# Values of the second attention in fp32, four heads in the column quarters of TensorE's array

## The chip, the cores and the metric

One core of one Trainium2 chip runs the whole program once. The metric is the device time of that core in microseconds. Three runs of the kernel before took 1970.2, 1972.2 and 1976.1 us, median 1972.2 us.

## What is computed

Input is x of 8 batches of 512 tokens with 128 channels. Two layers follow each other: attention and a gated feed-forward part. The change is in the second layer's attention, of which this is the core (16 heads of 8 channels):

```
q = heads(xn @ Wq + bq);  k = heads(xn @ Wk + bk);  v = heads(xn @ Wv + bv)
scores = q.k + rel_q + rel_k          # relative positions, both sides
probs = softmax(scores / sqrt(8))
ctx = probs @ v                       # 512 x 512 by 512 x 8, per batch and head
out = layernorm(ctx @ Wo + bo + xn)
```

## The kernel before, in words

All matmul operands of this attention are split in two fp16 parts, high and low, so that the result is near fp32.

`l1_prepare` normalises x, projects q, k and v in 8 chunks of 512 tokens and writes all to memory: q and k in two layouts each, v in rows. For v, DVE adds the bias (line 954), ACT makes the high part in fp16 (line 904), DVE the low part (line 958), and SP writes a row of 16 heads by 17 fp16 values: 8 high, a one, 8 low (line 846, 272 KB a chunk, two buffers). The queue of SP holds, in each chunk, two halves each of q_stack, q_groups, k_stack and k_groups, and then the row of v. The last line of the stage waits for all of these writes, and only then the attention's loads start.

`l1_attention` goes through 8 batches of 4 query tiles (128 queries), each in 16 slots. In slot i of a tile PE first makes the scores of 32 keys for all 16 heads, with the queries on the partitions, into a bank A (lines 1253 and 1259); ACT takes their high fp16 part (1329), DVE the low part (1358), and DVE the maxima of every fourth slot (1365). One tile behind, in `scores`, PE turns them so that keys lie on the partitions and adds the shift and the other relative term into a bank B: line 1273 (512 columns), sixteen of line 1278, sixteen of line 1283. ACT takes the exponential of a bank B twice, in fp16 into PH (1337) and in fp32 into PF (1339), and POOL subtracts the two into PL, the fp16 low part (1213). A unit is 8 heads (g = 0 or 1) of one tile; 8 slots of `scores` fill one.

Up to two tiles behind, in `values`, PE multiplies: the probabilities are the stationary side (128 x 128), 17 or 9 value columns the moving side. A unit takes 4 visits, one in each of 4 consecutive slots, and a visit does 2 heads times 4 key tiles times 2 parts, 16 matmuls. There are 64 units, so 256 visits. `values_at` says in which slots; g = 0 is visited in slots 14 and 15 and then 0 and 1 of the next tile, g = 1 in slots 6 to 9.

```
nc.tensor.matmul(O[g][:, o:o + DV], PH[:, g, r, h, :], w, ...)
mm = nc.tensor.matmul(O[g][:, o:o + DE], PL[:, g, r, h, :], w[:, 0:DE], ...)
```

DVE then adds the two halves and divides by the sum, which the column of ones has made (`divide`, lines 1396 to 1401), into the context cb; POOL stores the context of a batch (1218, at tile 1, slot 12 of the next batch). The order on each engine is the order of the calls in its `step`; each engine goes its own way and waits on counting semaphores (`a_ready`, `b_ready`, `p_ready`, `pl_ok`, `o_ready`, `c_ready`). Of the banks A there are four, of B two, of O two.

Lines of other stages that serve as a measure below: 1524 (fp32 turns of 128 x 128), 1534 (fp32 matmuls, 128 x 128 by 128 columns), 658 (fp32 matmuls of one column), 1657 (32 stationary columns), 1667 to 1675 (matmuls of 512 columns; 1675 works on 32 rows of the array).

Of the kernel before, what the change touches and what calls it, by code (L numbers as in the profile page):

```python
# [23 lines left out]
HG = 8  # L24
NHG = H1 // HG
DE = D1 + 1
DV = DE + D1
# [29 lines left out]
def build(nc, ins, out):  # L57
    ctx = ExitStack()
    with ctx:
# [34 lines left out]
        v_d = scratch("v_split", (TOK, H1 * DV), F16)  # L94
# [644 lines left out]
def layer1(nc, sb, pb, sem, ins, out, X, S, ident, ident_bf, ones_bf, dram):  # L739
    with ExitStack() as st:  # L740
# [6 lines left out]
        l1_attention(nc, sb, pb, sem, ins, S, toep, kbd, ident_bf, ones_bf, dram)  # L747
# [14 lines left out]
def l1_prepare(nc, sb, pb, sem, ins, X, XH, XL, toep, kbd, ident, dram):  # L762

    q_d, k_d, qx_d, kx_d, v_d, rb_d, ctx_d, xn_d = dram
    with ExitStack() as st:
# [22 lines left out]
        vf = sb("vf", [P, 2, 4, H1, D1], F32, st)  # L788
        vo = sb("vo", [P, 2, 4, H1, DV], F16, st)
# [13 lines left out]
        vp_ok, vf_ok, vh_ok, vo_ok, vones = (sem(n) for n in ("vp_ok", "vf_ok", "vh_ok", "vo_ok", "vones"))  # L803
# [9 lines left out]
        with nc.Block() as block:  # L813
            @block.sync
            def _(sp):
# [18 lines left out]
                for c in range(NCK):  # L834
# [24 lines left out]
            def _(pool):  # L859
                nc.gpsimd.memset(vo[:, :, :, :, D1:DE], 1.0).then_inc(vones, 1)  # L860
# [8 lines left out]
            def _(act):  # L869
# [10 lines left out]
                def project(n):  # L880
# [12 lines left out]
                    if n % 2 == 0:  # L893
                        if n >= 4:
                            act.wait_ge(rp_ok, n // 2 - 1)
                        nc.scalar.activation(qa[:, (n // 2) % 2, :], qf[:, 0, :], ACT.Abs).then_inc(abs_ok, 1)
                    else:
                        c = n // 2
                        act.wait_ge(vf_ok, c + 1)
                        if c == 0:  # L900
                            act.wait_ge(vones, 1)
                        if c >= 2:
                            act.wait_ge(v_out[c % 2], 16 * (c // 2))
                        nc.scalar.copy(vo[:, c % 2, :, :, 0:D1], vf[:, c % 2]).then_inc(vh_ok, 1)
# [13 lines left out]
            def _(dve):  # L918
# [19 lines left out]
                def project(c):  # L938
                    for k in range(2):
# [10 lines left out]
                        if k == 0:  # L950
                            dve.wait_ge(vp_ok, c + 1)
                            if c >= 2:
                                dve.wait_ge(vo_ok, c - 1)
                            nc.vector.tensor_tensor(vf[:, c % 2],
                                                    VP[c % 2][:, :].rearrange("p (t h e) -> p t h e", t=4, h=H1),
                                                    bv, ALU.add).then_inc(vf_ok, 1)
                    dve.wait_ge(vh_ok, c + 1)
                    nc.vector.tensor_tensor(vo[:, c % 2, :, :, DE:DV], vf[:, c % 2], vo[:, c % 2, :, :, 0:D1],
                                            ALU.subtract).then_inc(vo_ok, 1)
# [75 lines left out]
def l1_attention(nc, sb, pb, sem, ins, S, toep, kbd, ident_bf, ones_bf, dram):  # L1035
# [16 lines left out]
    NA, NB, NP32 = 4, 2, 4  # L1052
    assert SLOTS == NHG * LT * (P // QC)
    with ExitStack() as st:
# [9 lines left out]
        PF = sb("PF", [P, NP32, HG, QC], F32, st)  # L1064
        PH = sb("PH", [P, NHG, LT, HG, P], F16, st)
        PL = sb("PL", [P, NHG, LT, HG, P], F16, st)
# [4 lines left out]
        ol = sb("ol", [P, HG, D1], F32, st)  # L1071
# [3 lines left out]
        nv = NHG * LT * HG * DV // 2  # L1075
        ncx = LT * DIM
        vb = spare[:, 0:nv].bitcast(F16).rearrange("p (g t n) -> p g t n", g=NHG, t=LT)
        cb = spare[:, nv:nv + ncx].rearrange("p (t n) -> p t n", t=LT)
        nk = H1 * GROUPS // 2
        kc, qc = (spare[:, nv + ncx + i * nk:nv + ncx + (i + 1) * nk].bitcast(F16).rearrange("p (h a) -> p h a", h=H1)  # L1080
# [11 lines left out]
        b_ready, p_ready, pl_ok = sem("b_ready"), sem("p_ready1"), sem("pl_ok")  # L1092
        o_ready, o_step, c_ready, c_out = sem("o_ready1"), sem("o_step"), sem("c_ready"), sem("c_out")
# [32 lines left out]
        def values_at(b, t, i):  # L1126
# [17 lines left out]
        with nc.Block() as block:  # L1144
# [43 lines left out]
            def _(pool):  # L1188
# [13 lines left out]
                def step(b, t, i):  # L1202
                    if i == LAG and not past(t):
                        spread_q(b, t)
                    at = behind(b, t, i)
                    if at:

                        b0, t0, j = at
                        if t0 < LT:
                            g, r, half = split(j)  # L1210
                            o = slice(half * QC, (half + 1) * QC)
# [595 lines left out]
```

## Time and profile before

| | |
|---|---|
| median of 3 runs | 1972.2 us |
| profiled execution, span from first to last instruction | 1971.7 us |
| PE busy (matmul) | 1641.8 us, 83% |
| DVE busy | 1537.5 us, 78% |
| POOL busy | 1257.4 us, 64% |
| ACT busy | 1238.8 us, 63% |
| mean granted clock of TensorE | 0.926 |

Times are microseconds unless marked ns. PE is TensorE's matmul, PEld its weight load, which runs beside it; DVE is VectorE, ACT ScalarE, POOL GpSimd, SP the engine that issues most transfers. Matmuls are pipelined: the length of one in the trace is longer than the step to the next, so what a run of matmuls costs is read from starts. Behind a tile's names stand the shape of the array that is used (rows*columns, 128*128 or for example 128*32) and the partitions and elements of the operand. The granted clock is a share of 2.4 GHz. For this single core no more than the span is recorded of the profiled execution; what lies around it is not known.

### The profile page before, as it was taken

The numbers are of one execution on the slowest core, as the hardware profiler recorded it, in microseconds if no ns is written. First come the engines' busy times: TensorE is split into PE (matmuls) and PEld (weight loads), VectorE is DVE, ScalarE is ACT, GpSimd is POOL, SyncE is SP. The second block draws the span as 40 slices with busy tenths as digits, with TensorE's granted clock in tenths as the row PEclk, the third lists the DMA queues.
The fourth block names the chain that finished last, engine by engine and source line by source line (L and its number), as shares of the span: only waits on it lengthen the run. The fifth ranks groups of instructions, "written<-read, shape, count | busy, mean of one in ns | idle before, by whom it ended". The sixth has DMA issues, their size and how long they took to land. (4 is left out here: it accounts for less than half of the span.)

```text
span 1971.7 us, 80604 instructions
## 1 busy us (share of the span) xinstructions
PE 1641.8 (83%) x34082; PEld 1342.7 (68%) x34082; DVE 1537.5 (78%) x2818; ACT 1238.8 (63%) x2411; POOL 1257.4 (64%) x994
## 2 busy tenths in 40 slices
PE   1699999999865424989899998999989999948996
PEld 1466666666634213989899898998989989834553
DVE  7766666666678848899999999999899998554555
ACT  1355445544545423979789787887978878814444
POOL 0155555555556412887878887887878878816943
PEclk8799999999977667999999999999999999968998
DMA  3000000000000492011101111010111000040001
GB/s 101 1 2 1 0 0 0 0 0 0 0 1 1 148 315 61 9 31 31 30 8 28 31 31 31 21 30 18 28 30 32 20 18 12 4 135 1 1 1 43
DMA packets 119577, 61.99 MB, mean 31 GB/s; under 512 B 58720, under 2 KB 116576, under 8 KB 119296
## 3 DMA queue, kind: packets, MB, share of 16 engines
q1 hardware_dynamic: 118064, 55.28, 10.2%
q8 instruction: 250, 4.10, 0.9%
q0 software_dynamic: 672, 2.10, 0.3%
q10 hardware_dynamic: 560, 0.26, 0.1%
q14 instruction: 31, 0.25, 0.0%
HBM read 32.06 MB, written 25.56 MB: 29 GB/s over the span
## 5 line engine op out<-in xcount | busy, mean ns | idle before, releaser
L1213 POOL TENSOR_TENSOR PL<-PF,PH 128x512 f16<-128x512 f32 x512 | 659.7, 1306 | 194.5 <-ACT PF L1339 194.1
L1337 ACT ACTIVATE PH<-B 128x512 f16<-128x512 f32 x512 | 305.7, 597 | 115.3 <-PE B L1283 115.1
L1358 DVE TENSOR_TENSOR S1L<-A,S1H 128x512 f16<-128x512 f32 x512 | 331.2, 678 | 46.1 <-ACT S1H L1329 46.0
L1329 ACT CAST S1H<-A 128x512 f16<-128x512 f32 x512 | 302.2, 590 | 88.5 <-PE A L1259 87.9
L1278 PEld LDWEIGHTS B<-qd,toep_bwd 128*128 128x128 f16 x8192 | 280.5, 96 | 63.0 <-issue 3.3
L1283 PE MATMUL B<-idh,S1L 128*128 128x64 f16 x4096 | 310.6, 194 | 0.0
L1283 PE MATMUL B<-idh,S1H 128*128 128x64 f16 x4096 | 310.0, 193 | 0.0
L1339 ACT ACTIVATE PF<-B 128x512 f32<-128x512 f32 x512 | 303.0, 592 | 0.7
L1365 DVE TENSOR_REDUCE mq<-S1H 128x16 f32<-128x2048 f16 x128 | 290.7, 2271 | 0.0
L1278 PE MATMUL B<-qd,toep_bwd 128*128 128x32 f16 x8192 | 285.6, 177 | 0.0
L1253 PE MATMUL A<-kbd,qst 128*128 128x128 f16 x2048 | 203.6, 223 | 92.0 <-DVE kd L1422 36.2
L1283 PEld LDWEIGHTS B<-idh,S1L 128*128 128x128 f16 x4096 | 261.2, 98 | 0.0
L1283 PEld LDWEIGHTS B<-idh,S1H 128*128 128x128 f16 x4096 | 258.9, 98 | 0.0
L418 ACT ACTIVATE PH<-STP 128x384 f16<-128x384 f32 (+1 forms) x192 | 101.5, 529 | 230.8 <-PE STP L539 230.8
L381 POOL TENSOR_TENSOR PL<-PF,PH 128x384 f16<-128x384 f32 (+1 forms) x192 | 188.4, 996 | 46.1 <-ACT PF L421 46.0
L1259 PE MATMUL A<-kd,toep_fwd 128*128 128x64 f16 x4096 | 209.9, 194 | 0.0
L1273 PE MATMUL B<-dm,ones_bf 128*128 128x512 bf16 x512 | 195.8, 382 | 0.5 <-ACT PF L1339 0.4
L1253 PEld LDWEIGHTS A<-kbd,qst 128*128 128x128 f16 x2048 | 123.6, 99 | 97.2 <-issue 59.4
L1259 PEld LDWEIGHTS A<-kd,toep_fwd 128*128 128x128 f16 x4096 | 174.7, 99 | 0.0
L374 POOL TENSOR_TENSOR dmx<-ident_bf,mx 128x512 bf16<-128x512 bf16 x64 | 66.6, 1041 | 168.7 <-DVE mx L450 168.7
L439 DVE TENSOR_TENSOR qL<-QP,qH 128x512 f16<-128x512 f32 x64 | 44.2, 691 | 140.0 <-ACT qH L407 140.0
L1297 PE MATMUL O<-S,PH 128*128 128x17 f16 x2048 | 135.5, 171 | 2.4 <-POOL PL L1213 2.4
(265 smaller groups left out, 4378.8 us busy)
## 6 DMA issues: line engine op xcount, KB each, us to landing
q_stack<-hs SPq DMA_DIRECT2D x16, 256.0 KB, 3.5
q_groups<-hx SPq DMA_DIRECT2D x16, 256.0 KB, 3.3
k_stack<-hs SPq DMA_DIRECT2D x16, 256.0 KB, 3.3
k_groups<-hx SPq DMA_DIRECT2D x16, 256.0 KB, 3.3
S<-k_groups SPq DMA_DIRECT2D x32, 128.0 KB, 2.6
qst<-q_stack SPq DMA_DIRECT2D x16, 256.0 KB, 3.4
kbd<-k_stack SPq DMA_DIRECT2D x64, 64.0 KB, 2.0
S<-q_groups SPq DMA_DIRECT2D x32, 128.0 KB, 2.9
```

The costliest lines, as they stand in the source:

```text
L381: nc.gpsimd.tensor_tensor(PL[:, h % 2, o0:o1], PF[:, h % 2, o0:o1], PH[:, h % 2, o0:o1], ALU.subtract).then_inc(p_low, 1)
L1213: nc.gpsimd.tensor_tensor(PL[:, g, r, :, o], PF[:, j % NP32], PH[:, g, r, :, o], ALU.subtract).then_inc(pl_ok, 1)
L1253: nc.tensor.matmul(bank[:, 4 * q:4 * q + 4, :], qst[:, q, t * P:(t + 1) * P], kbd[:, q, :, i * KC:(i + 1) * KC], start=(q == 0), stop=Fals ...
L1259: mm = nc.tensor.matmul(bank[:, :, a * JG:(a + 1) * JG], fwd[:, y:y + P], kd[:, :, r:r + JG], start=False, stop=(a == KC // JG - 1), skip_ ...
L1273: nc.tensor.matmul(bank[:, :], ones_bf[:, :], dm[:, g, :, half * QC:(half + 1) * QC], start=True, stop=False, skip_group_check=True)
L1278: nc.tensor.matmul(v[:, :, a * JG:(a + 1) * JG], bwd[:, y:y + P], qd[:, t % 2, g * HG:(g + 1) * HG, l:l + JG], start=False, stop=False, sk ...
L1283: mm = nc.tensor.matmul(v[:, h, :], part[:, t % 2, g * HG + h, r * P:(r + 1) * P], idh[:, half * QC:(half + 1) * QC], start=False, stop=(h ...
L1329: nc.scalar.copy(S1H[:, t % 2, :, i * KC:(i + 1) * KC], A[i % NA][:, :].rearrange("p (h c) -> p h c", h=H1)).then_inc(s1_hi, 1)
L1337: nc.scalar.activation(PH[:, g, r, :, half * QC:(half + 1) * QC], bank, ACT.Exp, scale=SM1)
L1339: nc.scalar.activation(PF[:, j % NP32], bank, ACT.Exp, scale=SM1).then_inc(p_ready, 1)
L1358: nc.vector.tensor_tensor(S1L[:, t % 2, :, o], A[i % NA][:, :].rearrange("p (h c) -> p h c", h=H1), S1H[:, t % 2, :, o], ALU.subtract).the ...
L1365: nc.vector.tensor_reduce(mq[:, q, :], S1H[:, t % 2, :, q * P:(q + 1) * P], AX.X, ALU.max)\
```

## The change

The probabilities are kept in fp32 alone: one exponential into a PF that holds a whole set of units; PH, PL, POOL's subtraction and its semaphore go. The values are fp32 rows of 32 columns a head (8 values, a one, 23 zeros), in memory too. In `values` the sides are exchanged: a head's 32 value columns are stationary, and 128 queries of PF move past them. Four heads write four quarters of the partitions of O, two such groups lie beside each other. A visit is now one group of four heads and two key tiles: 8 calls in fp32. The result stands with channels on the partitions; ACT copies it to os (two slots before), PE turns it back in fp32 (`turn`, at slots 4 and 12), and DVE divides one slot later.

```diff
-DV = DE + D1
+DV = 32
...
-        v_d = scratch("v_split", (TOK, H1 * DV), F16)
+        v_d = scratch("v_rows", (TOK, H1 * DV), F32)
...
-                    sp.wait_ge(vo_ok, c + 1)
+                    sp.wait_ge(vf_ok, c + 1)
+                    if c == 0:
+                        sp.wait_ge(vones, 2)
                     sp.dma_start(v_d[c * 512:(c + 1) * 512, :].rearrange("(t p) n -> p t n", p=P),
-                                 vo[:, c % 2].rearrange("p t h e -> p t (h e)")).then_inc(v_out[c % 2], 16)
+                                 vf[:, c % 2].rearrange("p t h e -> p t (h e)")).then_inc(v_out[c % 2], 16)
...
-                nc.gpsimd.memset(vo[:, :, :, :, D1:DE], 1.0).then_inc(vones, 1)
+                nc.gpsimd.memset(vf[:, :, :, :, D1:DE], 1.0).then_inc(vones, 1)
+                nc.gpsimd.memset(vf[:, :, :, :, DE:DV], 0.0).then_inc(vones, 1)
...
-                        nc.scalar.copy(vo[:, c % 2, :, :, 0:D1], vf[:, c % 2]).then_inc(vh_ok, 1)
...
-                    nc.vector.tensor_tensor(vo[:, c % 2, :, :, DE:DV], vf[:, c % 2], vo[:, c % 2, :, :, 0:D1],
-                                            ALU.subtract).then_inc(vo_ok, 1)
...
+        def turn_at(b, t, i, late):
+
+            for g, at in ((0, LAG), (1, LAG + UC)):
+                if i == at + late and back(b, t, 2):
+                    return (*back(b, t, 2), g)
...
-                            nc.gpsimd.tensor_tensor(PL[:, g, r, :, o], PF[:, j % NP32], PH[:, g, r, :, o],
-                                                    ALU.subtract).then_inc(pl_ok, 1)
...
-                            if t == 1 and i == LAG + 8 and back(b, 0, 1):
+                            if t == 1 and i == SLOTS - 1 and back(b, 0, 1):
                                 store(b - 1)
...
-                        pe.wait_ge(pl_ok, (units(b, t) + g + 1) * UC)
+                        pe.wait_ge(p_ready, (units(b, t) + g + 1) * UC)
                         wait_for(pe, c_ready, units(b, t) + g - 1)
-                    for h in range(2 * k, 2 * k + 2):
-                        for r in range(LT):
-                            o, w = h * DV, vb[:, g, r, h * DV:(h + 1) * DV]
-                            nc.tensor.matmul(O[g][:, o:o + DV], PH[:, g, r, h, :], w,
-                                             start=(r == 0), stop=False, skip_group_check=True)
-                            mm = nc.tensor.matmul(O[g][:, o:o + DE], PL[:, g, r, h, :], w[:, 0:DE],
-                                                  start=False, stop=(r == LT - 1), skip_group_check=True)
+                    q = k // 2
+                    for r in range(k % 2 * 2, k % 2 * 2 + 2):
+                        for f in range(QUAD):
+                            h = q * QUAD + f
+                            mm = nc.tensor.matmul(O[g][f * DV:(f + 1) * DV, q * P:(q + 1) * P],
+                                                  vb[:, g, r, h * DV:(h + 1) * DV], PF[:, g, r, h, :],
+                                                  start=(q == 0 and r == 0), stop=(r == LT - 1), skip_group_check=True)
...
+                def turn(b, t, g):
+
+                    pe.wait_ge(os_ready, units(b, t) + g + 1)
+                    for q in range(HG // QUAD):
+                        mm = nc.tensor.transpose(O[g][:, 256 + q * P:256 + (q + 1) * P], os[:, g, q, :], ident[:, :])
+                    mm.then_inc(ot_ready, 1)
...
-                        nc.scalar.activation(PH[:, g, r, :, half * QC:(half + 1) * QC], bank, ACT.Exp, scale=SM1)
-                        wait_for(act, pl_ok, slots(b0, t0) + j + 1 - NP32)
-                        nc.scalar.activation(PF[:, j % NP32], bank, ACT.Exp, scale=SM1).then_inc(p_ready, 1)
+                        nc.scalar.activation(PF[:, g, r, :, half * QC:(half + 1) * QC], bank, ACT.Exp, scale=SM1)\
+                          .then_inc(p_ready, 1)
+                    at = turn_at(b, t, i, -2)
+                    if at and not past(at[1]):
+                        n = units(*at[0:2]) + at[2]
+                        act.wait_ge(o_ready, n + 1)
+                        nc.scalar.copy(os[:, at[2]], O[at[2]][:, 0:HG // QUAD * P].rearrange("p (q c) -> p q c", q=HG // QUAD))\
+                          .then_inc(os_ready, 1)
...
-                    nc.vector.tensor_copy(ol[:, :, :], o[:, :, DE:DV]).then_inc(o_step, 1)
-                    dve.wait_ge(o_step, n * 3 + 2)
-                    nc.vector.tensor_tensor(ol[:, :, :], o[:, :, 0:D1], ol[:, :, :], ALU.add).then_inc(o_step, 1)
-                    dve.wait_ge(o_step, n * 3 + 3)
-                    nc.vector.tensor_tensor(c, ol[:, :, :], bc_last(rz[:, :], D1), ALU.mult).then_inc(c_ready, 1)
+                    dve.wait_ge(o_step, n + 1)
+                    nc.vector.tensor_tensor(c, o[:, :, 0:D1], bc_last(rz[:, :], D1), ALU.mult).then_inc(c_ready, 1)
```

## Rows read from the trace of the kernel before

**Rows 1.** Page: span, and busy tenths in 40 slices

```profile
span 1971.7 us, 80604 instructions
...
PE   1699999999865424989899998999989999948996
...
DVE  7766666666678848899999999999899998554555
ACT  1355445544545423979789787887978878814444
POOL 0155555555556412887878887887878878816943
```

**Rows 2.** Busy time by engine of 790 to 1730 us (us, times), granted clock

```profile
790.00:1730.00 940.00, 899.13 (x26731) 831.65 (x26727) 860.37 (x1020) 786.16 (x1507) 770.10 (x549) 0.98 0.09 23
```

**Rows 3.** Waits of 790 to 1730 us: engine, line, releaser, total, times, longest

```profile
ACT PH L1337 <- PE B L1283: 115.1, 277, 1.1
...
PE A L1253 <- issue: 18.7, 7, 4.0
PE A L1253 <- DVE S1L L1358: 15.7, 11, 4.8
```

**Rows 4.** Timeline of PE around one visit of values (start, length, us)

```profile
1180.66 0.17 PE L1297 MATMUL O<-S,PH 128*128 128x17 f16 x1
...
1181.05 0.17 PE L1299 MATMUL O<-S,PL 128*128 128x9 f16 x1
1181.07 0.38 PE L1253 MATMUL A<-kbd,qst 128*128 128x128 f16 x4
```

**Rows 5.** Groups of instructions, 790 to 1730 us: busy us, mean ns, idle before

```profile
L1213 POOL TENSOR_TENSOR PL<-PF,PH 128x512 f16<-128x512 f32 x511 | 658.6, 1306 | 167.4 <-ACT PF L1339 167.0
...
L1339 ACT ACTIVATE PF<-B 128x512 f32<-128x512 f32 x509 | 301.2, 592 | 0.7
...
L1401 DVE TENSOR_TENSOR S<-ol,rz 128x64 f32<-128x64 f32 x64 | 40.8, 638 | 2.2
L1399 DVE TENSOR_TENSOR ol<-O,ol 128x64 f32<-128x64 f32 x64 | 14.3, 224 | 2.2
```

**Rows 6.** Fp32 matmuls by line: number, duration ns min/median/max, first and last start

```profile
L1534 PE MATMUL pc<-wo,CTt x64: 274/275/579, 1745.0 to 1767.6; 128*128 128x128 f32 x64
...
L1524 PE MATMUL tc<-ident,C x32: 272/347/454, 1739.7 to 1765.8; 128*128 128x128 f32 x32
```

**Rows 7.** Timeline of PE, runs of fp32 matmuls at the upper clock

```profile
612.32 1.00 PE L658 MATMUL QQ<-ones_f,H 128*128 128x1 f32 x8
...
1764.15 0.60 PE L1524 MATMUL tc<-ident,C 128*128 128x128 f32 x4
1764.59 1.06 PE L1534 MATMUL pc<-wo,CTt 128*128 128x128 f32 x8
...
1765.92 2.00 PE L1534 MATMUL pc<-wo,CTt 128*128 128x128 f32 x16
```

**Rows 8.** Timeline of PE, 32 stationary columns, one quarter, lower clock

```profile
1782.85 1.09 PE L1657 MATMUL W<-idh,cl 128*32 128x128 f16 x8 [0.18 <-ACT cwT L1702]
```

**Rows 9.** Timeline of PE in the experts, a change of the array's shape

```profile
1789.70 0.38 PE L1669 MATMUL G<-XL,wh 128*128 128x512 f16 x1
1790.01 0.38 PE L1675 MATMUL W<-cwT,pk 32*128 32x512 f16 x1
1790.33 0.39 PE L1667 MATMUL U<-XH,wh 128*128 128x512 f16 x1
1790.55 0.38 PE L1668 MATMUL U<-XH,wl 128*128 128x512 f16 x1
```

**Rows 10.** 680 to 740 us by engine, clock, DMA share; writes of values

```profile
680.00:720.00 40.00, 18.16 (x122) 10.63 (x122) 25.59 (x48) 22.12 (x38) 10.13 (x12) 0.67 1.02 334
720.00:740.00 20.00, 0.00 (x0) 0.00 (x0) 3.61 (x5) 0.00 (x0) 0.00 (x0) 0.50 0.99 281
...
v_split<-vo SPq DMA_DIRECT2D x8, 272.0 KB, 3.7
```

More of the change, by code:

```diff
@@ L802, in l1_prepare @@
         abs_ok, rp_ok, rb_ok, rb_out = (sem(n) for n in ("abs_ok", "rp_ok", "rb_ok", "rb_out"))
-        vp_ok, vf_ok, vh_ok, vo_ok, vones = (sem(n) for n in ("vp_ok", "vf_ok", "vh_ok", "vo_ok", "vones"))
+        vp_ok, vf_ok, vones = (sem(n) for n in ("vp_ok", "vf_ok", "vones"))
         v_out = [sem("v_out0"), sem("v_out1")]
@@ L1051, in l1_attention @@
     QG = H1 // 4
-    NA, NB, NP32 = 4, 2, 4
+    NA, NB = 4, 2
+    QUAD = P // DV
     assert SLOTS == NHG * LT * (P // QC)
@@ L1091, in l1_attention @@
         mx_step, dm_ok = sem("mx_step"), sem("dm_ok")
-        b_ready, p_ready, pl_ok = sem("b_ready"), sem("p_ready1"), sem("pl_ok")
-        o_ready, o_step, c_ready, c_out = sem("o_ready1"), sem("o_step"), sem("c_ready"), sem("c_out")
+        b_ready, p_ready = sem("b_ready"), sem("p_ready1")
+        o_ready, os_ready, ot_ready = sem("o_ready1"), sem("os_ready"), sem("ot_ready")
+        o_step, c_ready, c_out = sem("o_step"), sem("c_ready"), sem("c_out")
         def vb3(bank):
@@ L1204, in step @@
                         spread_q(b, t)
[L1205 to L1211, printed above, removed]
-                            pool.wait_ge(p_ready, slots(b0, t0) + j + 1)
-                            nc.gpsimd.tensor_tensor(PL[:, g, r, :, o], PF[:, j % NP32], PH[:, g, r, :, o],
-                                                    ALU.subtract).then_inc(pl_ok, 1)
                 def store(b):
@@ L1312, in step @@
                         values(*at)
+                    at = turn_at(b, t, i, 0)
+                    if at and not past(at[1]):
+                        turn(*at)
                 def batch(b):
@@ L1336, in step @@
                         act.wait_ge(b_ready, slots(b0, t0) + j + 1)
-                        nc.scalar.activation(PH[:, g, r, :, half * QC:(half + 1) * QC], bank, ACT.Exp, scale=SM1)
-                        wait_for(act, pl_ok, slots(b0, t0) + j + 1 - NP32)
-                        nc.scalar.activation(PF[:, j % NP32], bank, ACT.Exp, scale=SM1).then_inc(p_ready, 1)
+                        nc.scalar.activation(PF[:, g, r, :, half * QC:(half + 1) * QC], bank, ACT.Exp, scale=SM1)\
+                          .then_inc(p_ready, 1)
+                    at = turn_at(b, t, i, -2)
+                    if at and not past(at[1]):
+                        n = units(*at[0:2]) + at[2]
+                        act.wait_ge(o_ready, n + 1)
+                        nc.scalar.copy(os[:, at[2]], O[at[2]][:, 0:HG // QUAD * P].rearrange("p (q c) -> p q c", q=HG // QUAD))\
+                          .then_inc(os_ready, 1)
                 def batch(b):
@@ L1412, in step @@
                         diagonal(*back(b, t, 1), 1)
-                    at = i > 0 and values_at(b, t, i - 1)
-                    if at and at[3] == HG // 2 - 1 and not past(at[1]):
-                        divide(*at[0:3])
+                    at = turn_at(b, t, i, 1)
+                    if at and not past(at[1]):
+                        divide(*at)
                 def spread_k(b, q):
```

36 lines of the change are left out of this document (12 added, 24 removed).

## The prediction

> **What bounds the kernel now.** The page comes first [rows 1]: span 1971.7 us, and in the seventeenth to the thirty-fifth of its 40 slices, which hold the second attention, PE, DVE, ACT and POOL are all high, so a share alone decides nothing. The busy view of 790 to 1730 us [rows 2] puts PE at 899 of 940 us, DVE at 860, ACT at 786, POOL at 770, the granted clock at 0.98 (the 2.4 GHz level). The chain that ended last is no use here: it reaches back only through the experts, so the bound of this stretch must be read from waits. They [rows 3] say that ACT waited 115 us for PE's bank B, while PE waited 15.7 us for DVE and 18.7 us for nothing that is shown, at the seven turns of its loop. Then one visit of values on PE in order of time [rows 4]: the 16 matmuls follow each other every 0.026 us and bank A's begin at once. PE issues without a hole. So PE sets this stage's pace, with 41 us idle of 940; the other engines are 80 to 150 us behind it. Time saved on ACT or POOL is worth at most the part of those 41 us that they cause; a microsecond put on PE costs a microsecond.
>
> **The change, part by part.**
>
> *ACT and POOL.* The second exp and the subtraction go away: 301 us of ACT in line 1339 and 659 us of POOL in line 1213 [rows 5]. Neither is the pace. What they cost PE is the waits that other engines ended: 15.7 us for S1L [rows 3]. POOL's long operations may also be what stretches DVE's small multiply of 64 elements, all in SBUF, to 638 ns, where its neighbour with one operand in PSUM took 224 [rows 5]; DVE gains there and gets two operations fewer per unit, but it is not the pace either. I take 15 us off. Bounds: 0 and 41 (all of PE's idle time).
>
> *Values on PE, removed.* A visit is 16 matmuls from 1180.66 to 1181.07 [rows 4], 0.41 us; 64 units times 4 visits are 256 visits: 105 us off PE.
>
> *Values on PE, added.* A visit is now 8 calls of fp32 with 128 moving columns and 32 stationary ones. An fp32 call is two records: line 1534 makes 32 calls and shows 64 records, whereas the fp32 turns of line 1524 are 32 calls in 32 records [rows 6]. So a visit is again 16 records. At the same clock 16 such records last 2.00 us, less the 0.275 us of the last one, over 15 steps: 0.115 us a step, and the rows of 8 give (1.06 - 0.275)/7 = 0.112 [rows 6, 7]. Nothing in the trace has heads side by side in column quarters; the only narrow stationary side (line 1657, 32 columns) writes one and the same quarter every time and ran at 1.2 GHz, 8 in 1.09 us [rows 8]. So the price is bounded: from below by the step at which PE issues small matmuls here, 0.026 us a record, 105 us in all [rows 4]; from above by no overlap, 16 x 0.112 x 256 = 459 us. Between them I choose by the order of the records. The two records of a call use the same quarter, so the second has to stream after the first; only the second record of one head and the first of the next can run together, if matmuls start in order. That makes one step of 0.112 per call plus one to begin: 9 x 0.112 = 1.008 us a visit, 258 us in all.
> The Trainium skill, page "TensorE: Matmul & The Clock Gate", Part 3 (Packing small matmuls), says that matmuls in different column groups run at the same time, but start and end strictly in program order, and gives 2.38 times for three column tiles; no run here shows it. By that factor per tile (estimate, 3.2 times for four) the visits would cost 459/3.2 = 143 us and the kernel would come out near 2078 us; that factor is for tiles that alternate at every matmul, which fp32 records do not.
>
> *Switching the array's shape.* Each visit goes from 128*128 to 128*32 and back. The profile has such a change in the experts, in the row direction: a start at 1789.70, the next, in the other shape, at 1790.01, and back at 1790.33, where the same 512 columns without a change take 0.22, from 1790.33 to 1790.55 [rows 9]. That is 0.09 and 0.10 us beyond the step, some 0.20 a visit, 51 us. Bounds: 0 (a change in the column direction may be free) and 0.4 a visit (102 us, if the fp32 weights are loaded only after it: one step of 0.112 more each way). I take 51, the nearest row.
>
> *Turning back.* Two fp32 turns a unit, 128 in all, 0.11 us each (4 in 0.60 us, less 0.272, over 3 [rows 7]): 14 us on PE. They wait for ACT's copy of O, 256 columns, which stands two slots ahead; ACT is 115 us of waits and 301 us of exp below the pace, so the copy hides. Queued behind the turn's wait on PE are the next slot's A matmuls, and all engines wait for those; if the copy were late, each of 64 units would pay. I cost it at nothing: a slot is about 1.8 us, the copy some 0.4 (estimate, two thirds of the 0.59 us of line 1339 [rows 5]). The division moves one slot after the turn, the store of ctx to slot 15 on POOL's queue, where behind it stands only the next spread of queries, at the next tile's slot 4, on a POOL that has lost most of its work; DVE needs cb free only at tile 2, slot 5, some 11 us later. Nothing.
>
> *The value rows through memory.* Before: 8 writes of 272 KB [rows 10]. After: 512 fp32 a row, 1024 KB each, 6.2 MB more in all. They fall between 680 and 740 us, when the DMA engines are busy at a share of 1.02 and 0.99 and, after 720, nothing else but a little of DVE runs [rows 10]: this stretch is bound by transfers, and the attention starts when it ends. At 334 GB/s it is 18 us. Bounds: 0 and 22 (at the 281 GB/s of the last 20 us). I take 18. ACT's copy and DVE's subtraction of this stage fall away in the shadow of the transfers; POOL's memset of the padding lies before the first tile is ready. The loads of vb, four times as large, are spread over 900 us in which DMA is a tenth busy. Nothing.
>
> **The sum**, against the profiled 1971.7 us: -105 + 258 + 51 + 14 - 15 + 18 = +221, 2193 us. The median of the runs shown is 1972.2, half a microsecond more; I leave it out. About 0.3% (6 us) is what a measurement of this kernel can tell from no change.
>
> **The rivals.**
> *A. All four quarters overlap.* If the two records of a call are no hindrance, or each streams in half a step, the effect is that four records share a step: 4 x 0.112 = 0.45 us a visit, 115 us, and the sum is -105 + 115 + 51 + 14 - 15 + 18 = +78, 2050 us. For it: a one-column fp32 call (line 658) takes the same step as 128 columns, 8 records in 1.00 us [rows 7], so the 0.112 may be the load of 128 fp32 weights, and with 32 of them the streaming alone may be short. Against it: at 128 columns the streaming could as well be the 0.112.
> The Trainium skill, page "FP8 and Floating Point Precision", section TensorE Precision Notes, gives true fp32 four passes through the array. By that, two passes of 128 columns a record are 107 ns at 2.4 GHz, an estimate that agrees with the 0.112 measured here and speaks against A.
> *C. No overlap.* Heads in different quarters go one after another: 459 us for the values, +422, 2394 us. For it: the trace never shows two matmuls stream together. Against it: nothing but the shape of the array.
> *D. Faster.* The place is the visit; it decides below a price of (105 - 51 - 14 + 15 - 18)/256 = 0.14 us a visit, a third of today's, or 0.34 if the change of shape is free. It needs full overlap, streaming far under 0.112, and a free change. At 8 x 0.026 = 0.21 us a visit (one record a call) with free switches: -105 + 53 + 14 - 15 + 18 = -35, 1937 us. What speaks for it is only that no row shows column quarters; rows 6 and 9 speak against both its halves. The change is meant to free ACT and POOL, and on those it does what it says; it needs PE not to be the pace, and it is.
> *E. No overlap, and the fp32 weights load in the open as well*, so that a step is over 0.112: beyond 2405 us.
>
> **The numbers.** My forecast 0.46, A 0.22, C 0.18, D 0.08, about no change 0.04 (A with switches free and the value rows hidden would already be near it), E 0.02. Likeliest: 2193 us, whose own range is 2140 (step of 8, smaller switch, DMA hidden) to 2250 (switch of 0.4). Over the cases: 2035, a little below A, to 2405, above C. Faster by over 0.3%: 0.08; within: 0.04; slower: 0.88.
>
> **What the changed profile would show.** L1213 and the second exp of L1339 gone, ACT and POOL under 60% in the attention, and PE near full. The attention starts about 18 us later, with the DMA share still 1.0 before it. The steps between the records of values in a row: alternately about 0.112 and close to 0 says my forecast; four close together, A; 0.112 each, C; under 0.026, D. From the last value record to the first of bank A, 0.1 over the step: the switch. Wrong in kind would be PE with holes in front of the turns (ACT's copy late), a lower granted clock in the attention, or DVE as the pace.

## The result, and the profile after

The changed kernel takes 2048.6 us, median of 4 runs (2045.5 to 2053.3), against 1971.6 us: a ratio of 1.039, 95% interval 1.0372 to 1.0408. It is slower, as forecast, but by 77 us and not by 221; the number is that of rival A (2050). The profiled execution has a span of 2043.8 us, 72.1 more than before; the accounts below are made between the two spans.

The page after, the same parts as [rows 1]:

```profile
span 2043.8 us, 79155 instructions
...
PE   1698898888672517999999999999999999967997
...
DVE  8666666666596529787878778787787877545555
ACT  1455555555453504666566565665656656524444
POOL 0255555555476102110101111010110101006943
```

In the attention PE is at 9 in every slice from the seventeenth to the thirty-fifth; the other three have fallen away from it. The waits of 815 to 1800 us, the attention without its start, and below the busy time by engine as in [rows 2]:

```profile
POOL qd L1195 <- PE B L1269: 742.7, 30, 47.0
ACT PF L1333 <- PE B L1269: 240.4, 501, 1.2
DVE S1L L1359 <- ACT S1H L1325: 208.2, 207, 1.8
...
PE A L1239 <- issue: 22.5, 6, 3.9
```

```profile
815.00:1800.00 985.00, 962.08 (x26459) 835.62 (x26460) 743.55 (x880) 578.53 (x1045) 113.47 (x37) 0.98 0.11 28
```

ACT waits 240 us for bank B where it waited 115 [rows 3]; PE waits for other engines no more than 0.4 us in this stretch; what is left are stops at the turns of its loop. It is busy 962 of 985 us, at the same granted clock of 0.98.

A visit on PE, to be laid beside [rows 4]. Four answers of the timeline, each over a stretch that begins at 1009.90 and ends at 1010.05, .15, .25 and .36 (start, length, line, number of records begun):

```profile
1009.96 0.32 PE L1284 MATMUL O<-PF,vb 128*32 128x128 f32 x4
1009.96 0.43 PE L1284 MATMUL O<-PF,vb 128*32 128x128 f32 x8
1009.96 0.54 PE L1284 MATMUL O<-PF,vb 128*32 128x128 f32 x12
1009.96 0.65 PE L1284 MATMUL O<-PF,vb 128*32 128x128 f32 x16
```

```profile
1009.84 0.19 PE L1269 MATMUL B<-idh,S1L 128*128 128x64 f16 x1
```

```profile
1010.54 0.40 PE L1239 MATMUL A<-kbd,qst 128*128 128x128 f16 x4
```

Four records begin together, and every 0.109 us four more (0.134 the first time): all four quarters stream at once. The visit takes 0.58 us from its first record to bank A's, and 0.12 us pass between the last narrow matmul before it and its start, where 0.03 passed before. Four steps of 0.109 are 0.436; what is left, 0.141 in the visit and 0.094 ahead of it, is what a visit pays beside its streaming, 0.235. The greater part stands at the two changes of the array's shape: 0.094 going in, and coming out 0.205 from the last record to bank A's where a step is 0.109, so 0.096. The other 0.045 lie within the visit, in its first step and in the little distances between the four records of a group.

The start of the attention. PE's first matmul of the attention in the timeline of 720 to 765 us, then the busy view of the stretch before it (PE, PEld, DVE, ACT, POOL, clock, DMA share, GB/s) and the writes and loads of the value rows, as in [rows 10]:

```profile
764.48 0.59 PE L1239 MATMUL A<-kbd,qst 128*128 128x128 f16 x4 [41.56 <-DVE kd L1420]
```

```profile
720.00:740.00 20.00, 0.28 (x4) 0.18 (x4) 10.68 (x15) 2.34 (x4) 2.37 (x3) 0.54 1.03 330
740.00:756.00 16.00, 0.00 (x0) 0.00 (x0) 0.00 (x0) 0.00 (x0) 0.00 (x0) 0.50 1.00 306
```

```profile
v_rows<-vf SPq DMA_DIRECT2D x8, 1024.0 KB, 5.7
vb<-v_rows SPq DMA_DIRECT2D x16, 512.0 KB, 3.9
```

Before, this first matmul began at 748.7 us; now 16 us more pass with full DMA and no engine at work. The account of the 72 us, by the starts in the two traces:

| part | forecast | measured |
|---|---|---|
| old visits off PE, 256 x 0.407 | -105 | -104 |
| fp32 streams, 256 x 4 x 0.109 | +258 | +112 |
| change of shape, 256 x 0.235 | +51 | +60 |
| turns, 64 x (0.142 + 0.109) | +14 | +16 |
| rest of the attention's +58.2 (forecast: PE's idle time) | -15 | -26 |
| later start of the attention | +18 | +15.8 |
| from the last O to the end of the program | 0 | -1.9 |

The -26 is a remainder, not a reading. PE was busy for 920.9 of the attention's 979.6 us before and is for 999.8 of 1037.8 now, so its idle time fell from 58.7 to 38.0 us; that is 21 of the 26, and the other 5 stay open.

### The profile page after: what moved, and what is told of

Read it like the earlier page. It is cut to its first block and busy times, and to the rows that moved or that the text cites. A ratio compares the mean times of both kernels' runs of the same rounds, so it can differ in the third digit from the quotient of the medians.

```text
span 2043.8 us, 79155 instructions
## 1 busy us (share of the span) xinstructions
PE 1716.6 (84%) x34146; PEld 1360.3 (67%) x34210; DVE 1424.1 (70%) x2682; ACT 1033.4 (51%) x1955; POOL 601.5 (29%) x483
## 5 line engine op out<-in xcount | busy, mean ns | idle before, releaser
L1359 DVE TENSOR_TENSOR S1L<-A,S1H 128x512 f16<-128x512 f32 x512 | 340.8, 686 | 211.8 <-ACT S1H L1325 211.0
L1195 POOL TENSOR_TENSOR qd<-S,gm 128x2048 f16<-128x2048 f16 x32 | 119.1, 3722 | 748.2 <-PE B L1269 742.7
L1284 PE MATMUL O<-PF,vb 128*32 128x128 f32 x4096 | 166.3, 281 | 0.4 <-ACT PF L1333 0.4
L450 DVE TENSOR_REDUCE mx<-AXP 128x1 f32<-128x512 f32 (+3 forms) x256 | 113.0, 484 | 20.8 <-PE AXP L520 20.8
L551 PE MATMUL OP<-V0H,PH 128*128 128x129 f16 x640 | 113.1, 222 | 5.5 <-issue 5.3
```

Of the source, the lines that this page charges most:

```text
L1195: nc.gpsimd.tensor_tensor(*spread(qd[:, t % 2], qc[:, :, t * P // JG:(t + 1) * P // JG]), ALU.mult)\
L1284: mm = nc.tensor.matmul(O[g][f * DV:(f + 1) * DV, q * P:(q + 1) * P], vb[:, g, r, h * DV:(h + 1) * DV], PF[:, g, r, h, :], start=(q == 0 a ...
L1359: nc.vector.tensor_tensor(S1L[:, t % 2, :, o], A[i % NA][:, :].rearrange("p (h c) -> p h c", h=H1), S1H[:, t % 2, :, o], ALU.subtract).the ...
```

## The experiments

The ratio of each experiment is taken against runs of the kernel before on the same chip; from chip to chip their medians lie between 1972 and 1976 us. "After" means the changed kernel, 2048.6. It was measured beside other runs than the experiments were, so a difference in us between two of these kernels is sure to some 4 us and no better. Some expectations name 2044, the span of the profiled execution after, and a step of 0.089 us: that is the distance from the last record of a group to the first of the next, where 0.109 is from start to start.

### How the four quarters share the array

**Two calls of a head in a row.**

```diff
-                    for r in range(k % 2 * 2, k % 2 * 2 + 2):
-                        for f in range(QUAD):
+                    for f in range(QUAD):
+                        for r in range(k % 2 * 2, k % 2 * 2 + 2):
```

> Same 8 calls a visit, but the two calls of a head follow each other (head outside, key tile inside). Theory S (a quarter streams one record at a time, different quarters together, and a step of some 0.09 to 0.11 us is streaming): the 4 records of a head must follow each other, only the last overlaps the next head's first, 13 steps a visit instead of 4, so a visit of about 1.4 + 0.2 us instead of 0.58 and about 2250 to 2290 us in all. Theory L (the step is the load of 4 x 32 fp32 columns of weights, and streams never wait for each other): the order is of no account, visit 0.58 us, 2044 us. Theory H (the hardware or the program plays all first records of four calls, then all second ones, whatever the order): as L.

2054.9 us in one run. The visit is 0.60 us, four records still begin as a group (0.013 instead of 0.007 us apart), and the groups still stand 0.109 us apart. The part of theory S that was my forecast carried to this order falls: a call that has to wait for its quarter does not hold back the next one of another quarter. Theory H would give the same picture; the last run of this section decides on it. The timeline of one visit, with 16 records in hardly more time than before (the first row is the answer over a stretch that ends at 1100.10):

```profile
1100.02 0.34 PE L1284 MATMUL O<-PF,vb 128*32 128x128 f32 x4
1100.02 0.66 PE L1284 MATMUL O<-PF,vb 128*32 128x128 f32 x16
1100.62 0.40 PE L1239 MATMUL A<-kbd,qst 128*128 128x128 f16 x4
```

**Two heads, one head.**

```diff
-                        for f in range(QUAD):
+                        for f in range(QUAD if isinstance(b, int) and b == 0 and t == 0 else 1):   # or 2
```

> Leaves out the calls of two of the four heads in every visit (except in the first tile): 4 calls, 8 records a visit. Theory S with records played pass by pass: four groups of two records, the steps stay at 0.09 to 0.11, visit about 0.56 us as with four heads, total within 5 us of 2044. Theory L (16 loads of 32 columns are the price, 0.023 us each): steps half as long, visit 0.19 + 0.2 = 0.39 us, total about 2044 - 256 x 0.19 = 1996 us.

> Leaves out three of the four heads in every visit (except in the first tile): 2 calls, 4 records a visit, all in one quarter. Theory S: four steps of 0.09 to 0.11 as with four heads, visit about 0.55 us, total within 8 us of 2044: three heads of four are free. Theory L: 4 loads, 0.09 + 0.2 us, total about 1970 us.

2043.2 and 2035.7 us, one run each. With two heads a visit has four groups of two records, with one head four single records, and every time the step is 0.109 us. The visit with a quarter of the work takes 0.56 us instead of 0.58:

```profile
1097.16 0.62 PE L1284 MATMUL O<-PF,vb 128*32 128x128 f32 x4
1097.72 0.40 PE L1239 MATMUL A<-kbd,qst 128*128 128x128 f16 x4
```

Three heads of four ride along for 0.02 us a visit, and theory L (weight loads add up) falls. With one head the span is 9.7 us under after, a little more than the 8 that theory S allowed; the visits explain 5 of them.

**Half the moving columns.**

```diff
-                            mm = nc.tensor.matmul(O[g][f * DV:(f + 1) * DV, q * P:(q + 1) * P],
-                                                  vb[:, g, r, h * DV:(h + 1) * DV], PF[:, g, r, h, :],
+                            n = P if isinstance(b, int) and b == 0 and t == 0 else P // 2
+                            mm = nc.tensor.matmul(O[g][f * DV:(f + 1) * DV, q * P:q * P + n],
+                                                  vb[:, g, r, h * DV:(h + 1) * DV], PF[:, g, r, h, 0:n],
```

> Leaves out half of the queries in the values' matmuls (64 moving columns instead of 128, except in the first tile). Theory S: the steps fall from 0.089 to about 0.05 us, visit 0.58 to about 0.42, total about 2044 - 40 = 2004 us. Theory L: the steps stay at 0.089, total 2044.

1993.2 us, 55 less than after where S said 40; the step falls to 0.056 us and the visit to 0.36:

```profile
1108.06 0.43 PE L1285 MATMUL O<-PF,vb 128*32 128x64 f32 x16
1108.42 0.40 PE L1239 MATMUL A<-kbd,qst 128*128 128x128 f16 x4
```

So the step is streaming, as theory S has it: 0.109 us for a record of 128 fp32 columns with 32 weight columns a quarter. That the one-column call with 128 fp32 weights takes as long [rows 7] would then be another limit of the same size; no run here shows which.

**All eight calls of a quarter in a row**, on top of one visit a unit (below).

```diff
-                    q = k // 2
-                    for r in range(k % 2 * 2, k % 2 * 2 + 2):
-                        for f in range(QUAD):
+                    for f in range(QUAD):
+                        for q in range(HG // QUAD):
                             h = q * QUAD + f
...
+                            for r in range(LT):
```

> One visit a unit, but all 8 calls of a quarter in a row before the next quarter's. Every quarter has a queue of its own that takes a whole call every 0.0066 us (theory Q): the quarters start 8 x 0.0066 = 0.053 us after each other and then run together, the visit grows from 1.89 to about 2.05 us, total about 2018 + 10 us. If only a few calls are looked ahead (theory W): the quarters run one after another or in part, up to 32 calls x 0.218 = 7.0 us a visit, more than 2100 and up to 2340 us.

2271.1 us in one run, between the ends of theory W; the timeline shows the visit grown from 1.89 to 5.89 us. The first two rows are answers over stretches that end at 1107.05 and 1107.50, the third over the whole visit:

```profile
1105.75 1.50 PE L1285 MATMUL O<-PF,vb 128*32 128x128 f32 x12
1105.75 1.97 PE L1285 MATMUL O<-PF,vb 128*32 128x128 f32 x20
1105.75 5.96 PE L1285 MATMUL O<-PF,vb 128*32 128x128 f32 x64
1111.64 0.40 PE L1239 MATMUL A<-kbd,qst 128*128 128x128 f16 x4
```

Twelve records begin one by one in 1.3 us, then eight in 0.45. A record does not name its quarter; by the starts of all 64 and the order of the calls, a quarter's first record begins only with the thirteenth of 16 records of the quarter before, that is when that quarter has one call running and one waiting. Then both run side by side for four records. 64 records less 3 x 4 shared are 52 steps of 0.109, 5.67 us; the 0.12 beside the streaming (0.141 less the distances within groups) and 0.03 more at each of the three changes of quarter make 5.88 of the 5.89. So a quarter accepts one fp32 call beyond the one that runs; a third for the same quarter stops everything behind it, and theories Q and H fall. The head-by-head order had just two calls a quarter and fits in.

One thing these runs leave open. Two fp32 calls are also four records, and fp32 calls begin 0.007 us apart where fp16 calls, of one record each, begin 0.003 to 0.004 apart (below). So PE may hand over record by record just as well, and the limit of a quarter may be four records instead of two calls. A run with more than two fp16 calls in a row for one quarter would tell; there is none.

### The change of shape

**Fewer, longer visits.**

```diff
                     at = values_at(b, t, i)
-                    if at and not past(at[1]):
-                        values(*at)
+                    if at and not past(at[1]) and at[3] % 4 == 3:   # or % 2 == 1
+                        for k in range(at[3] - 3, at[3] + 1):       # or at[3] - 1
+                            values(*at[0:3], k)
```

> All four visits of a unit made in one, in the slot of the last: 64 visits instead of 256, the same calls. If each visit pays for two changes of the array's shape (0.094 us in, 0.096 us out in the trace of the changed kernel), 192 x 0.19 = 36 us go: about 2012 us. If the gaps are only an edge effect that would have been waited for anyway, or the longer block starves the other engines: no more than 10 us go.

> The four visits of a unit made in two: 128 instead of 256. If the change of shape has a fixed price a visit, half of what one visit a unit saves against 256 must not be enough: 128 x 0.19 = 24 us of the 31 that went with 64 visits; about 2024 us. If the gain came from the place of the work and not from the number of changes: anywhere else, say 2035 or more.

One visit a unit: 2017.6 us (ratio 1.0213, 1.0177 to 1.0248); two: 2022.8 (1.0236, 1.0219 to 1.0253). Against after, 31 and 26 us went; taken by the two ratios it would be 35 and 30, and from the first matmul of bank A to the last of O the attention became 31.6 and 24.2 us shorter. A price of 0.235 us a visit makes 45 and 30. The first halving bears it out, 24 to 30 of 30; of the second only 5 to 7 of 15 arrive. The waits of the kernel with one visit (800 to 1680 us) show one place of the loss that the changed kernel has not:

```profile
PE A L1239 <- issue: 21.4, 6, 4.0
PE B L1264 <- issue: 9.7, 6, 1.9
```

Six stops of 1.6 us in a run of matmuls, with nothing shown that PE waited for. Each lies just behind a turn of PE's loop, as here, 1.5 us after the stop at the turn itself:

```profile
1369.69 0.60 PE L1239 MATMUL A<-kbd,qst 128*128 128x128 f16 x4 [3.46 <-issue]
...
1372.80 0.54 PE L1264 MATMUL B<-qd,toep_bwd 128*128 128x32 f16 x14 [1.60 <-issue]
```

The granted clock is the other place. After each turn of the loop it stands at the lower of its two levels, 1.2 GHz, for some us, and with one visit a unit it does so for longer. Three turns in each of these stretches, the changed kernel first (columns as in [rows 2]):

```profile
1250.00:1630.00 380.00, 368.46 (x10116) 320.50 (x10116) 292.48 (x345) 223.04 (x403) 45.54 (x15) 0.98 0.12 30
1110.00:1490.00 380.00, 364.27 (x10376) 332.83 (x10373) 299.94 (x357) 222.27 (x415) 45.57 (x15) 0.96 0.12 31
```

Over the whole attention the lower level is granted for 60 us in the changed kernel, 63 with two visits and 80 with one. A visit at the lower level, at 1007.28 us in the trace after, took 1.01 us where one at the upper took 0.58, so 20 us more of it cost about 10 (estimate). Stops and clock together come to more than the 13 us by which the attention fell short of 45. What PE stops for stays open.

### The value rows through memory

**Nine columns written instead of 32.**

```diff
-        vf = sb("vf", [P, 2, 4, H1, DV], F32, st)
+        vf = sb("vf", [P, 2, 4, H1, DE], F32, st)
...
-                        sp.dma_start(vb[:, g], vs[b, g]).then_inc(v_in[g], 16)
+                        for r in range(LT):
+                            sp.dma_start(vb[:, g, r].rearrange("p (h e) -> p h e", h=HG)[:, :, 0:DE], vs[b, g, r]).then_inc(v_in[g], 16)
```

> The rows of v are written with 9 instead of 32 columns a head (288 KB instead of 1024 KB a chunk) and padded in the attention's own tile, which is cleared once; the loads are made of 36-byte pieces. If the 16 us by which the attention starts later are the bytes of these rows, the start goes back to about 749 us and the whole to about 2032 us. Rival: the start stays late (it was the waits around vf), or the small pieces of the loads slow the attention itself, so 2048 or more.

2036.0 us (1.0315, 1.0285 to 1.0345), 13 less. PE's first matmul in the timeline of 720 to 752 us, and the transfers:

```profile
751.23 0.59 PE L1242 MATMUL A<-kbd,qst 128*128 128x128 f16 x4 [36.20 <-DVE kd L1423]
```

```profile
v_rows<-vf SPq DMA_DIRECT2D x8, 288.0 KB, 3.8
vb<-v_rows SPq DMA_DIRECT2D x64, 36.0 KB, 2.4
```

The start is back at 751.2 us (748.7 in the kernel before, and 752.8 in the variant of it with the second exponential left out, below), and the attention is as long as before the edit (1038.3 against 1037.8 us): the later start was the bytes, and loads in pieces of 36 bytes cost nothing in the open.

**Both together** (one visit a unit, narrow rows).

> One visit a unit and the narrow rows of v together. If both gains are of different places (PE's steps in the attention, transfers before it) they add up: 2049 - 31 - 13 = 2005 us, still 33 us above the kernel before. Rival: the transfers saved are given back later, since the attention is paced by something else: 2015 or more.

2000.5 us (1.0129, 1.0112 to 1.0146). The two gains add up: they lie in different places. With fp32 values this is the best I found, and still slower than the kernel before.

### The turn

```diff
-                    if at and not past(at[1]):
+                    if at and isinstance(at[0], int) and at[0] == 0 and at[1] == 0:    # PE's turn and ACT's copy
...
-                    dve.wait_ge(ot_ready, n + 1)
+                    dve.wait_ge(o_ready, n + 1)
```

> Leaves out the turning back and ACT's copy of O (except in the first tile); the division reads what stands in the bank. If the turns cost what their steps on PE show (0.142 + 0.109 us a unit, the copy hidden): 63 x 0.25 = 16 us less, about 2032 us. If PE also lost time waiting for the copy: 2020 us or less.

2038.9 us (1.0325), 10 less where 16 were expected. PE's stops at the turns of its loop grew meanwhile from 22.5 to 28.6 us over 800 to 1680 us, which is as much as the missing part. That the copy was late is excluded: in the changed kernel PE waited for it once, 0.5 us.

### What the other engines cost the kernel before

**Second exponential and subtraction left out of the kernel before.**

```diff
-                            nc.gpsimd.tensor_tensor(PL[:, g, r, :, o], PF[:, j % NP32], PH[:, g, r, :, o],
-                                                    ALU.subtract).then_inc(pl_ok, 1)
...
-                        nc.scalar.activation(PF[:, j % NP32], bank, ACT.Exp, scale=SM1).then_inc(p_ready, 1)
...
-                            mm = nc.tensor.matmul(O[g][:, o:o + DE], PL[:, g, r, h, :], w[:, 0:DE],
+                            mm = nc.tensor.matmul(O[g][:, o:o + DE], PH[:, g, r, h, :], w[:, 0:DE],
```

> The kernel before, with the second exponential and the subtraction on POOL left out and PE's low-part matmuls reading PH in place of PL: PE's work is the same to the instruction. Theory PE (PE sets the pace, the rest costs only waits): 10 to 25 us less than before, about 1955 us. Rival (ACT and POOL share the pace): the 300 us of ACT and 660 us of POOL show up as 50 us or more, under 1920 us.

1954.8 us (0.9904, 0.9876 to 0.9932), 17 us less than the 1972.1 beside it. This is the direct measure of my first step: 660 us of POOL and 300 us of ACT are worth 17 us, since PE sets the pace.

### fp16 in the quarters

**The changed kernel in fp16.** PF, vf, vb and v_rows are F16 instead of F32.

> The changed kernel with probabilities and value rows in fp16, high part only (the low parts are left out). Theory S: a call is one record of 128 columns, two groups of four a visit, a step of 0.056 us: visit about 0.11 + 0.10 = 0.21 us instead of 0.58 with the same 0.094 in front; 256 x 0.36 = 92 us less on PE, and half of the bytes of the value rows, 8 us: about 1950 us. If the steps were weight loads: a similar fall; then the group's step would be well under 0.056.

1975.5 us (1.0011, 0.9999 to 1.0023). The visit is 0.228 us with a step of 0.056, near what was said (0.21), but 25 us of the gain did not arrive. Within a group the calls begin 0.003 to 0.004 us apart. The waits of 800 to 1680 us have 24 us more than the 22.5 of the changed kernel in one row, the stops at the turns of the loop, and the lower clock is granted for 78 us of the attention instead of 60:

```profile
PE A L1239 <- issue: 46.1, 6, 8.0
```

**Both fp16 parts in the quarters, one visit a unit.** The kernel before with this `values`, the turn, and a padded vb:

```diff
+                    for q in range(HG // QUAD):
+                        for r in range(LT):
+                            for part in (PH, PL):
+                                for f in range(QUAD):
+                                    h = q * QUAD + f
+                                    mm = nc.tensor.matmul(O[g][f * DW:(f + 1) * DW, q * P:(q + 1) * P],
+                                                          vb[:, g, r, h * DW:(h + 1) * DW], part[:, g, r, h, :], ...
```

> The kernel before (two exponentials, fp16 parts, POOL's subtraction, rows of v of 17 fp16), with the sides exchanged as in the change: the 17 fp16 value columns of a head stationary, padded to 32, PH and PL moving, four heads in the column quarters, one visit a unit, turned back in fp32. Every operation of the kernel before is there. By the steps seen so far (0.056 us for four fp16 calls of 128 columns, 0.19 a visit, 0.25 for the turn): 16 x 0.056 + 0.19 + 0.25 = 1.34 us a unit instead of 1.64, 64 x 0.30 = 19 us less than before, about 1953 us. Rival: ACT and POOL, which are both back, now stand in the way of a block of 0.9 us, and nothing is won: 1970 or more.

1979.0 us (1.0015, 1.0004 to 1.0026): nothing won. The visit took 1.01 us; with 0.09 ahead of it and 0.25 for the turn that is 1.35 a unit, against the 1.34 worked out. I then took the other engines' work away:

```diff
-                            nc.gpsimd.tensor_tensor(PL[:, g, r, :, o], PF[:, j % NP32], PH[:, g, r, :, o],
-                                                    ALU.subtract).then_inc(pl_ok, 1)
...
-                        nc.scalar.activation(PF[:, j % NP32], bank, ACT.Exp, scale=SM1).then_inc(p_ready, 1)
...
-                            for part in (PH, PL):
+                            for n, part in enumerate((PH, PH)):
```

> The run with fp16 parts in the quarters, without the second exponential and POOL's subtraction, PE's low-part calls reading PH: PE's work is that of the run before it to the call. If the 19 us that the quarters save on PE were lost there to the other engines (DVE, ACT and POOL close behind), they come out now on top of the 17 us that the same omission gave without quarters: about 1976 - 19 - 17 = 1940 us. If the quarters save nothing, for a cost on PE that is overlooked: 1958 us, as the kernel before with the same omission.

1954.5 us (0.9894, 0.9877 to 0.991), the same as without quarters; the attention takes 960.6 us against 960.5. So it was not ACT and POOL that took the gain, and the rival named for the run before falls as its cause. The waits of PE there (800 to 1680 us):

```profile
PE A L1264 <- DVE S1L L1385: 23.6, 7, 4.0
PE B L1289 <- issue: 10.0, 7, 1.9
```

Five of the seven waits put down to DVE stand at the turns of the loop, where other traces show no releaser; they are the same stops of 3.6 to 4.0 us. Of the seven in the second row six are again those of 1.1 to 1.9 us just behind a turn. With them PE is idle for 37.8 us of this stretch against 29.6 in the kernel without quarters. The granted clock differs too. Three turns of the loop in each, without quarters first:

```profile
1080.00:1440.00 360.00, 345.41 (x10319) 321.23 (x10315) 307.06 (x401) 219.16 (x389) 45.57 (x15) 0.98 0.12 28
1080.00:1440.00 360.00, 343.32 (x10393) 313.81 (x10390) 304.59 (x400) 221.41 (x414) 45.54 (x15) 0.96 0.15 28
```

Over the attention the lower level is granted for 88 us against 66. At half the speed that is some 11 us (estimate), and with the 8 of idle time it makes up for the 64 x 0.27 = 17 us that the quarters saved by the starts. By this account the quarters do save what was worked out, and the stretch behind each turn of the loop takes it back; no run without those stops shows it directly. Both the stops and the longer lower clock come with the long visits, here and above; I have not found what PE stops for.

**High part only, in the quarters.** The same with `for part in (PH,)`.

> The same, and the low-part calls left out altogether: probabilities in fp16 alone, values in high and low part as in the kernel before. 8 groups of four calls less a unit, 0.056 us each, are 29 us: about 1911 us, if PE still sets the pace. If DVE does by now, 1925 or more.

1927.9 us (0.9761, 0.9743 to 0.978). 27 us of 29 arrived. It beats both kernels, but the probabilities are fp16 alone in it, and so it is not a like for like answer.

## Why the prediction was right and wrong

**PE sets the pace: right.** From 815 to 1800 us PE waits for other engines 0.4 us, and ACT and POOL are worth 17 us to the kernel before, inside the bounds of 0 to 41 and near the 15 taken. In the change itself PE's idle time fell by 21 us. One reading was off: the loop has six turns within the attention, five of the seven waits of 18.7 us stand there, and so does one of 4.8 us that is put down to DVE. So the stops at the turns were 23 us before as they are after.

**Old visits: right**, 0.41 us each.

**The price of the new visits: wrong, and this is the step that failed.** I wrote "only the second record of one head and the first of the next can run together, if matmuls start in order" and made 9 steps of 0.112, 258 us, out of it. Measured are 4 steps of 0.109, 112 us; the difference of 146 us is almost all of the miss of 144. The premise was that the two records of a call stand in one line with all others, so that the next call has to wait for the second. The runs show that a call is handed over 0.007 us after the one before, and that what waits in one quarter, the second record or a second call, does not hold back the others, as long as no third call comes for it. The lower bound of 105 us held, but its reason did not: I took the 0.026 us between small matmuls as the least for a record, and records for different quarters begin 0.007 us apart.
The Trainium skill, page "TensorE: Matmul & The Clock Gate", Part 3, says that matmuls of different tiles overlap and start some 4 ns apart. The 3 to 4 ns between the fp16 calls here agree, the 7 ns between fp32 calls are near it. I took its rule that matmuls start and end strictly in program order for a reason against overlap. The head-by-head run goes against that rule: with one head the records of a quarter begin 0.109 us apart or more, so the four that begin within 0.04 us there belong to four quarters, and the first calls of the second, third and fourth head begin before the second call of the first. Here the measurement decides.

**Rival A named the number for a reason that is half right.** Of its two ways, "the two records of a call are no hindrance" holds and "each streams in half a step" does not: with half the columns the step halves, so at 128 columns it is full streaming. The Trainium skill, page "FP8 and Floating Point Precision", section TensorE Precision Notes, gives true fp32 four passes; the 107 ns a record that I estimated from it agree with the measured step of 109 ns. They fix the step, and the step does not decide about overlap, so they did not speak against A.

**Change of shape: right in kind, too small by 9 us.** The two changes cost 0.094 and 0.096 us, as in the experts' row; the 9 us are the 0.045 a visit beside them.

**Turn: right**, 16 for 14 by the starts, and the copy is hidden. Left out, the turns gave back 10.

**The value rows: right**, 15.8 for 18; with the narrow rows 13 of them went.

**Range and chances.** The range of 2035 to 2405 holds the 2048.6, near its lower end. The likeliest case was the wrong one, with 0.46 against 0.22 for A.

## What to carry to other kernels

Four heads in the column quarters cost TensorE hardly more than one (0.58 us a visit against 0.56), provided no more than two fp32 calls in a row go to one quarter; look to the order of calls, not to how the records of a call are split. Against that stand some 0.235 us for every visit to the quartered array, there and back. Fewer, longer visits save it, but here part of the saving was lost again behind the turns of PE's loop, in stops and in a lower granted clock; so read the attention's length and the granted clock, and not only the visit. And freeing two engines that wait for a third is worth only the waits that they cause: here 960 us of work for 17 us.

## What the runs showed of the hardware that was not expected

- With POOL's long subtractions gone, DVE's operations that read SBUF twice got faster: kd from 3061 ns to 2285, dm from 2002 to 1222, though nothing about them had changed. The last multiply of the division went from 638 to 225, but one of its operands now lies in PSUM. The rows of 790 to 1730 us before, then those of 815 to 1800 us after:

```profile
L1384 DVE TENSOR_TENSOR dm<-ident_bf,mx 128x1024 bf16<-128x1024 bf16 x62 | 124.1, 2002 | 2.3
L1422 DVE TENSOR_TENSOR kd<-S,gm 128x2048 f16<-128x2048 f16 x28 | 85.7, 3061 | 0.0
L1385 DVE TENSOR_TENSOR dm<-ident_bf,mx 128x1024 bf16<-128x1024 bf16 x62 | 75.7, 1222 | 4.5 <-PE B L1269 2.2
L1420 DVE TENSOR_TENSOR kd<-S,gm 128x2048 f16<-128x2048 f16 x28 | 64.0, 2285 | 0.0
```

  The experiments tell the cause. The same multiply with both operands in SBUF, over 815 to 1680 us: first in the kernel before without subtraction and second exponential, then in the one with both and the quarters:

```profile
L1396 DVE TENSOR_TENSOR S<-ol,rz 128x64 f32<-128x64 f32 x59 | 14.9, 252 | 2.0
L1433 DVE TENSOR_TENSOR S<-ol,rz 128x64 f32<-128x64 f32 x58 | 37.8, 652 | 2.0
```

  Where no work of POOL overlaps it, it takes 224 to 226 ns, 61 times of 62 from 800 to 1700 us in the first of these kernels, with ACT busy beside it all the same; the one time that a long operation of POOL overlaps it, it takes 1850 ns. So it is POOL that slows it, and not ACT.

- PE's stops at the six turns of its loop are 23 us in sum in the kernel before and in the changed one, 28 to 29 where work was left out, and 46 with fp16: part of a saving is given back there. What PE waits for is not in the trace.
- The one-visit kernels stop once more for 1.1 to 1.9 us just behind each of these turns, and the lower clock is granted for longer after it: with fp32 values for 80 us of the attention, and 69 with narrow rows, where 256 visits had 60 and 57.
